# Lookup ids for ScalarE from SBUF by a repeating DMA, and layer 3, fold and second tile rearranged, in an embedding tower

## The diff under test

- The host also hands in the hot ids as 16-bit numbers. One DMA a table writes a row of them to all 128 partitions of `hot_ids_all`; the first is issued by ACT, the others by SyncE ahead of the table's load. ACT's distances read that tile, and PE spreads the ids once a table, for DVE.
- In ORDER layer 3 of tiles 0 and 1 comes ahead of the next Gram product.
- In `fold` the pair of chunks 1 and 3 comes first and signals `pair_folded`; in the pair part of layer 1, PE takes chunks 1 and 2 of all blocks after that signal, and chunk 0 of each block after `folded`.
- WHOLE_TILES goes from 2 to 1: the second tile is gathered and transposed unit by unit, as the last two are.
- y lies in the tile `distance`.

```diff
--- before.py
+++ after.py
...
@@ -50,7 +51,7 @@
 FIRST_HOT = 1 + GATHERED
 WARM_UP = (6, 5)
 TILES = BATCH // P
-WHOLE_TILES = TILES // 2
+WHOLE_TILES = 1
 WIDE = GATHERED % 4
 STREAMED = GATHERED - WIDE
 FIRST_STREAMED = 1 + WIDE
...
@@ -86,9 +87,9 @@
 
 ORDER = (("gram", 0), ("turn", 7), ("gram", 1), ("turn", 8), ("gram", 2), ("turn", 9), ("gram", 3),
          ("gram", 4), ("dense", 0), ("pairs a", 0), ("turn", 10), ("gram", 5), ("pairs b", 0), ("turn", 11), ("gram", 6),
-         ("layer 2", 0), ("turn", 12), ("gram", 7), ("layer 3", 0), ("gram", 8), ("dense", 1), ("pairs a", 1), ("turn", 13),
-         ("gram", 9), ("pairs b", 1), ("turn", 14), ("gram", 10), ("layer 2", 1), ("turn", 15), ("turn", 16), ("gram", 11),
-         ("layer 3", 1), ("turn", 17), ("gram", 12), ("dense", 2), ("pairs a", 2), ("pairs b", 2), ("turn", 18),
+         ("layer 2", 0), ("turn", 12), ("layer 3", 0), ("gram", 7), ("gram", 8), ("dense", 1), ("pairs a", 1), ("turn", 13),
+         ("gram", 9), ("pairs b", 1), ("turn", 14), ("gram", 10), ("layer 2", 1), ("turn", 15), ("turn", 16), ("layer 3", 1), ("gram", 11),
+         ("turn", 17), ("gram", 12), ("dense", 2), ("pairs a", 2), ("pairs b", 2), ("turn", 18),
          ("gram", 13), ("layer 2", 2), ("turn", 19), ("gram", 14), ("layer 3", 2), ("gram", 15), ("dense", 3),
          ("pairs", 3), ("layer 2", 3), ("layer 3", 3))
 
...
@@ -175,7 +177,7 @@
         b2_sb = sb("b2_sb", [P, N2])
         h1 = sb("h1", [P, N1, P])
         h2 = sb("h2", [P, N2, P])
-        y = sb("y", [1, BATCH])
+        y = distance[0:1, 0, :]
         ident = sb("ident", [P, P])
 
         ps_t = psum("ps_t", [P, 2, BANK])
...
@@ -215,6 +218,7 @@
         h2_zeroed = sem("h2_zeroed")
         ident_ready = sem("ident_ready")
         half_folded = sem("half_folded")
+        pair_folded = sem("pair_folded")
         second_copies = sem("second_copies")
         transposed = sem("transposed")
         xt_dve = sem("xt_dve")
...
@@ -306,6 +310,8 @@
                 if i >= 2:
                     sp.wait_ge(lo_ready, i - 1)
                 whole = HOT_P // 16 * 16
+                if i:
+                    sp.dma_start(hot_ids_all[:, i, :], hot_ids_16[i:i + 1].broadcast_to([P, BATCH])).then_inc(act_ids_landed[i], 16)
                 sp.dma_start(table[0:whole, i % 2, :], src[0:whole]).then_inc(table_landed[i % 2], 16)
                 sp.dma_start(table[whole:HOT_P, i % 2, :], src[whole:HOT_P]).then_inc(table_landed[i % 2], 16)
 
...
@@ -391,9 +397,8 @@
 
             def spread_ids(i):
 
-                for e in (1, 0):
-                    pe.matmul(ps_g[0:HOT_P, e, i % 2, :], select[:, i, :], hot_ids_r[:],
-                              start=True, stop=True).then_inc(ids_spread, 1)
+                pe.matmul(ps_g[0:HOT_P, 0, i % 2, :], select[:, i, :], hot_ids_r[:],
+                          start=True, stop=True).then_inc(ids_spread, 1)
 
             def look_up(i):
 
...
@@ -489,15 +494,17 @@
                 def pairs(n, c):
 
                     return pe.matmul(l1_block(t, n), w1p_sb[:, c, n * P:(n + 1) * P], z[:, t % 2, PACKED[c][0], :],
-                                     start=False, stop=(c == FOLDED - 1), skip_group_check=True)
+                                     start=False, stop=(c == 0), skip_group_check=True)
 
                 if t == 0:
                     pe.wait_ge(w1p_landed, 16)
+                pe.wait_ge(pair_folded, (t + 1) * UNITS)
+                for n in blocks:
+                    for c in range(1, FOLDED):
+                        pairs(n, c)
                 pe.wait_ge(folded, (t + 1) * UNITS)
                 for n in blocks:
-                    for c in range(FOLDED):
-                        last = pairs(n, c)
-                    last.then_inc(l1_done, 1)
+                    pairs(n, 0).then_inc(l1_done, 1)
 
             def layer_2(t):
 
...
@@ -572,8 +579,8 @@
                     mask = second_sb[:, masks, None, None].broadcast_to([P, masks.stop - masks.start, QUADS, GPU])
                     return dve.copy_predicated(samples[:, chunks], mask, samples[:, others])
 
+                take(slice(1, 4, 2), slice(2, 4), slice(2, 5, 2)).then_inc(pair_folded, 1)
                 take(slice(0, 1), slice(0, 1), slice(5, 6)).then_inc(half_folded, 1)
-                take(slice(1, 4, 2), slice(2, 4), slice(2, 5, 2))
                 dve.wait_ge(half_folded, n + 1)
                 take(slice(0, 1), slice(1, 2), slice(6, 7)).then_inc(folded, 1)
 
...
@@ -594,7 +601,7 @@
             dve.tensor_tensor(row_numbers[:], streamed_ids[:, 0], streamed_ids[:, 1], ALU.add).then_inc(row_numbers_ready, 1)
             dve.wait_ge(codes_landed, 16)
             for i in range(HOT):
-                dve.wait_ge(ids_spread, 2 * i + 2)
+                dve.wait_ge(ids_spread, i + 1)
                 if i >= 2:
                     dve.wait_ge(looked_up, i - 1)
                 for first, end in HOT_DVE_STEPS:
...
@@ -657,19 +664,20 @@
                 act.copy(hi[:, i % 2, :], table[:, i % 2, :]).then_inc(hi_ready, 1)
 
             act.dma_start(hot_ids_sb[:], hot_ids).then_inc(hot_ids_landed, 16)
+            act.dma_start(hot_ids_all[:, 0, :], hot_ids_16[0:1].broadcast_to([P, BATCH])).then_inc(act_ids_landed[0], 16)
 
             act.wait_ge(h2_zeroed, 1)
             act.activation(h1[:, 0, 0:1], h2[:, 0, 0:1], ACT.Abs)
             act.wait_ge(codes_landed, 16)
             for i in range(HOT):
 
-                act.wait_ge(ids_spread, 2 * i + 1)
+                act.wait_ge(act_ids_landed[i], 16)
                 if i >= 2:
                     act.wait_ge(looked_up, i - 1)
                 if i >= 1:
                     act.wait_ge(hot_act, i)
                 for c in range(HOT_ACT):
-                    last = act.activation(distance[:, c, :], ps_g[0:HOT_P, 1, i % 2, :], ACT.Abs,
+                    last = act.activation(distance[:, c, :], hot_ids_all[0:HOT_P, i, :], ACT.Abs,
                                           bias=codes_sb[:, 1, HOT_DVE + c:HOT_DVE + c + 1])
                 last.then_inc(distances, 1)
                 cut_hi(i)
...
@@ -761,6 +769,7 @@
         "ids": np.concatenate([ids[:, wide].reshape(TILES, P, WIDE).transpose(1, 0, 2).reshape(P, -1), streamed_ids], axis=1),
         "singly_ids": by_unit[:, TILES - 1, STREAMED - 1].reshape(1, P),
         "hot_ids": ids[:, hot].T,
+        "hot_ids_16": np.ascontiguousarray(ids[:, hot].T).view(np.uint16)[:, ::2],
         "codes": np.stack([row_numbers, -row_numbers], axis=1),
         **{f"tbl_{f}": np.asarray(inputs[f"tbl_{f}"]) for f in wide + hot},
         "streamed_table": np.concatenate([np.asarray(inputs[f"tbl_{f}"]) for f in streamed]),
```

More of the change, by code:

```diff
@@ L31 @@
 I32 = mybir.dt.int32
+U16 = mybir.dt.uint16
 ALU = mybir.AluOpType
@@ L139, in slot_tables, with build @@
     return [f for f in range(TABLES) if f not in hot], hot
-def build(nc, r_dense_x, dense_t, ids, singly_ids, hot_ids, codes, second, wide_tables, streamed_table, last_tables, hot_tables, w1_pairs, w1_dense, w2, w3, b1, b2, out):
+def build(nc, r_dense_x, dense_t, ids, singly_ids, hot_ids, hot_ids_16, codes, second, wide_tables, streamed_table, last_tables, hot_tables, w1_pairs, w1_dense, w2, w3, b1, b2, out):
     with ExitStack() as ctx:
@@ L157, in build @@
         hot_ids_sb = sb("hot_ids_sb", [HOT, BATCH], I32)
+        hot_ids_all = sb("hot_ids_all", [P, HOT, BATCH], U16)
         hot_ids_r = sb("hot_ids_r", [P, BATCH], F32R)
@@ L189, in build @@
         hot_ids_ready = sem("hot_ids_ready")
+        act_ids_landed = [sem(f"act_ids_landed_{i}") for i in range(HOT)]
         hot_ids_zeroed = sem("hot_ids_zeroed")
@@ L344, in _ @@
             sp.wait_ge(y_dve, TILES)
-            sp.dma_start(out, y[:]).then_inc(y_stored, 16)
+            sp.dma_start(out, y).then_inc(y_stored, 16)
             sp.wait_ge(y_stored, 16)
@@ L782 @@
             for f in range(STREAMED - BLOCKS, STREAMED)]
-    build(nc, aps["r_dense_x_dram"], aps["dense_t_dram"], aps["ids_dram"], aps["singly_ids_dram"], aps["hot_ids_dram"], aps["codes_dram"], aps["second_dram"],
+    build(nc, aps["r_dense_x_dram"], aps["dense_t_dram"], aps["ids_dram"], aps["singly_ids_dram"], aps["hot_ids_dram"], aps["hot_ids_16_dram"], aps["codes_dram"], aps["second_dram"],
           [aps[f"tbl_{f}_dram"] for f in wide], aps["streamed_table_dram"], last, [aps[f"tbl_{f}_dram"] for f in hot],
```

## What the kernel has to compute

```python
# 26 tables, ids (512, 26), r_dense_x (512, 128)
e = stack([tbl_f[ids[:, f]] for f in range(26)], axis=1)       # (512, 26, 128)
c = concatenate([e, r_dense_x[:, None, :]], axis=1)            # (512, 27, 128)
z = einsum('bfd,bgd->bfg', c, c)[:, triu_i, triu_j]            # 351 products a sample
h = concatenate([z, r_dense_x], axis=1)                        # (512, 479)
h = maximum(h @ W_top1 + b_top1, 0)                            # 512 wide
h = maximum(h @ W_top2 + b_top2, 0)                            # 256 wide
y = h @ W_top3                                                 # (512, 1)
```

## Where the time went without the edit

| | before |
|---|---|
| median of 3 runs | 117.79 us (116.38 to 117.80) |
| profiled execution | 116.26 us |
| its span | 114.4 us |
| PE busy | 104.3 us (91%) |
| PE weight loads busy | 91.0 us (80%) |
| DVE busy | 83.5 us (73%) |
| ACT busy | 87.4 us (76%) |
| GpSimd busy | 71.1 us (62%) |
| DMA | 11.17 MB, mean 98 GB/s |

### Its profile

How to read it: one execution, slowest core, us unless ns; L and a number is a source line. 1 busy time by engine, 2 the same in 40 slices (tenths; PEclk the granted TensorE clock), 3 DMA queues, 4 the chain that set the end, 5 groups by cost and what they waited for, 6 DMA issues and landing times.

```text
span 114.4 us, 2491 instructions
## 1 busy us (share of the span) xinstructions
PE 104.3 (91%) x706; PEld 91.0 (80%) x706; DVE 83.5 (73%) x226; ACT 87.4 (76%) x209; POOL 71.1 (62%) x77
## 2 busy tenths in 40 slices
PE   5999999999999989779599989979999899996692
PEld 5967787787877766779599989869998799985690
DVE  5299979999998991389999664783874971959411
ACT  5399999999999996098965699962998943978031
POOL 2777777678777777777767777776777771000000
PEclk9999999999999999999999999999999999999999
DMA  4894563827254367941211211121121121000000
GB/s 52 249 247 117 159 210 86 228 53 224 84 190 154 121 185 188 353 139 60 60 47 47 75 47 47 56 63 51 48 73 50 46 66 32 0 0 0 0 0 1
DMA packets 6131, 11.17 MB, mean 98 GB/s; under 512 B 2308, under 2 KB 3589, under 8 KB 6118
## 3 DMA queue, kind: packets, MB, share of 16 engines
q1 hardware_dynamic: 3830, 6.35, 18.9%
q0 software_dynamic: 2272, 4.66, 14.7%
q10 hardware_dynamic: 16, 0.02, 0.1%
HBM read 11.01 MB, written 0.00 MB: 96 GB/s over the span
## 4 chain that ended last, share of the span: by engine, by line
PE 36%; ACT 33%; DVE 21%; issue 8%; ACTq 0%; DVEq 0%
DVE z L278 12%; PE ps_g L471 11%; ACT distance L672 10%; PE ps_m L491 7%; ACT onehot L677 7%; ACT hi L657 6%; ACT z L278 5%; PE ps_m L511 5%; DVE z L573 3%; PE ps_m L413 3%; PE ps_t L450 3%; PE ps_t L390 3%; DVE onehot L602 2%; PE ps_m L484 2%; ACT xt L712 1%
## 5 line engine op out<-in xcount | busy, mean ns | idle before, releaser
L278 DVE COPY z<-ps_g 32x56 f32<-32x56 f32 x128 | 33.0, 258 | 12.6 <-PE ps_g L471 11.0
L278 ACT COPY z<-ps_g 32x56 f32<-32x56 f32 x128 | 33.2, 260 | 11.4 <-PE ps_g L471 9.9
L361 POOL DMA_INDIRECT rows<-streamed_table_dram,row_numbers x32 | 32.9, 1028 | 9.8 <-issue 9.8
L379 POOL DMA_INDIRECT rows<-streamed_table_dram,row_numbers x31 | 29.3, 944 | 9.4 <-issue 9.4
L471 PE MATMUL ps_g<-xt 128*128 128x112 f32 x256 | 31.4, 276 | 2.0 <-DVE z L278 1.2
L471 PEld LDWEIGHTS ps_g<-xt 128*128 128x128 f32 x256 | 29.8, 192 | 3.0 <-issue 2.8
L602 DVE TENSOR_TENSOR onehot<-ps_g,codes_sb 125x1024 fp32r<-125x1024 f32 (+1 forms) x16 | 23.0, 1476 | 2.1 <-PE ps_g L395 2.1
L413 PE MATMUL ps_m<-onehot,hi 125*128 125x512 f32 x64 | 18.6, 418 | 0.6 <-DVE onehot L602 0.3
L672 ACT ACTIVATE distance<-ps_g,codes_sb 125x512 f32<-125x512 f32 x24 | 14.8, 697 | 2.2 <-PE ps_g L395 1.8
L413 PE MATMUL ps_m<-onehot,lo 125*128 125x512 f32 x64 | 15.9, 391 | 0.0
L413 PEld LDWEIGHTS ps_m<-onehot,hi 125*128 125x128 f32 x64 | 10.8, 188 | 6.1 <-DVE onehot L602 2.0
(11 more groups left out here) (39 smaller groups left out, 79.6 us busy)
## 6 DMA issues: line engine op xcount, KB each, us to landing
table<-tbl_dram SPq DMA_DIRECT2D x8, 448.0 KB
rows<-streamed_table_dram SPq DMA_DIRECT2D x128, 0.5 KB
rows<-streamed_table_dram,row_numbers POOLq DMA_INDIRECT x63, 2.5
w1p_sb<-w_pairs_dram SPq DMA_DIRECT2D x1, 768.0 KB, 6.6
w_sb<-w_dram SPq DMA_DIRECT2D x1, 512.0 KB
table<-tbl_dram SPq DMA_DIRECT2D x8, 52.0 KB
rows<-r_dense_x_dram SPq DMA_DIRECT2D x1, 256.0 KB, 5.9
w1d_sb<-w_dense_dram SPq DMA_DIRECT2D x1, 256.0 KB
```

Of the source, the lines that this page charges most:

```text
L278: last = copy(dst, src)
L361: pool.indirect_dma_start(out=rows[:, t, f, :], out_offset=None, in_=streamed_table, in_offset=bass.IndirectOffsetOnAxis(ap=row_numbers[:, ...
L379: pool.indirect_dma_start(out=rows[:, t, FIRST_STREAMED + at, :], out_offset=None, in_=streamed_table, in_offset=bass.IndirectOffsetOnAxis ...
```

## Expected

PE, DVE and ACT were taken to share the limit in the lookup stage. From 117.8 us, 0.3 us there and 0.4 from fold split and tile-1 moves, with layer 3 at zero, gave 117.1 us, range 115.4 to 118.7.

## Timing with the edit

Run time went up by 6.0%.

The kernel takes 123.75 us (median of 4 runs, 123.26 to 125.68), before 117.09 us (median of 4, 116.07 to 117.80). The ratio is 1.060 (95% interval 1.053 to 1.068): slower by about 7 us. It is taken without the run of 125.68 us, which fell in a slower state of the chip (granted clock 0.959), so it is not the quotient of the two medians. The profiled execution took 123.77 us, of which the span is 122.0 us; before it was 114.4 us.

A forecast was written before the change was run, and what follows sets the result against it.

The forecast's parts named there:

- the ids' way to ACT: Lookup stage: ACT's distances read ids from SBUF; up to 1.2 us gained, mostly taken back by late ids, 0.3 us kept.
- SyncE's pace: Lookup stage: another issue of about 0.4 us a table on SyncE's back-to-back loads takes back most of the 1.2 us.
- a gain of 1.2 us: Lookup stage: at most 0.3 us of two tables' 9.80 us can go, 1.2 us over eight tables.
- 0.4 us at the start: Start of the lookup stage: DVE starts 0.4 us earlier, after the first spread instead of the second.
- The landing: Lookup stage: an id load lands in 2.0 us, so the last ids, issued near 36.5 us, arrive near 38.6.
- The way to slower: Late ids and tables pace tables from the fourth at SyncE's 5.5 us, h2 waits add 1.5: 120.3 us; slower 0.11.
- PE's waits for h2: Layer 3 moved earlier: PE must wait for h2; zero in sum with y's wait, 1.5 us in the slower case.
- rearrangement: After the lookup stage: layer 3 earlier gives zero, the fold split and cheaper tile-1 moves some 0.4 us.
- the wait for y: PE's wait ahead of the dense product at 75.27 us, removed by earlier layer 3; zero in sum with h2's wait.
- The split of the fold: Fold and pair part of layer 1: with the cheaper tile-1 moves, some 0.4 us gained.
- The cheaper moves of the second tile: Tile 1: moves of 0.51 instead of 0.67 us; with the fold split, some 0.4 us gained.

## Afterwards

### Why the prediction was wrong

The forecast was 117.1 us, 0.7 us under the 117.8 that the kernel before was then known by (its median over four runs is 117.09), in a range of 115.4 to 118.7; measured were 123.75. The main cause of the 7 us is how the ids reach ACT. With the eight ids DMAs taken out and the rest of the change kept, the kernel took 118.16 us against 116.28 before (ratio 1.016 instead of 1.060), and the first Gram product came at 46.98 us instead of 53.26: 6.28 of the 7.6 us that the profiled span grew by. The step that failed is the one on the ids' way to ACT: it said that late ids, at SyncE's pace, take back most of a gain of 1.2 us and leave 0.3. Measured, there was no such gain, and the delivery of the ids cost 6.3.

**The start was left out of the sum.** The forecast gave DVE 0.4 us at the start and asked nothing of ACT's first ids. They are a DMA of 128 KB, issued at 1.38 us beside the loads of two tables and of the second table's ids; its wait on the chain is 5.90 us long, and ACT began at 7.37 us, where it had read the copy in PSUM at 4.66. With the first ids through PSUM again the first Gram product came at 50.76 us, 2.5 us sooner. The other 3.8 of the 6.28 us are the pace of ids and tables, to which the next two steps belong.

**The landing was priced at half of what it was.** The forecast let an id load land in 2.0 us, the time of a load of 68 KB whose rows have addresses of their own. The ids took 4.2 us in the median, because 128 partitions read the same 1 KB: with 128 copies in HBM the same bytes took 2.3 us, the first Gram product came 1.98 us sooner and the kernel took 121.44 us. The Trainium skill, in DMA: Bandwidth & Descriptors, section Anatomy of one DMA, fits a DMA of the GpSimd path as 2.0 us plus bytes over 436 GB/s, an estimate of 2.3 us for 128 KB. The copies agree (2.3 us, on SyncE's path); the repeated row, at 4.2 us, doesn't.

**SyncE's pace was seen and taken for less than it was.** The forecast had the last ids issued at 36.5 us, arriving at 38.6, and let that only take back a gain. By its own figures that is a delay and not a smaller gain: 38.6 is 0.9 us later than the 37.67 at which ACT had begun those distances before. And they were issued at 40.15. The period was nearly right (5.5 us forecast, 5.63 measured, 5.13 before), but it starts from table 3, whose loads wait for table 1's work and came 2.40 us late (11.54 us instead of 9.14); five periods of 0.5 us more added 2.6, where the forecast had 1.3 in all (36.5 against 35.19). Then nothing downstream had slack: from the last table load (40.57 us) the chain runs through load, high part and matmuls to the first Gram product. That the issue alone costs was shown in the kernel before: one more DMA of 64 bytes a table, 0.3 us of issue each, moved the first Gram product by 1.37 us and the time by 1.0% (0.5 to 1.6%). With the copies of the ids issued ahead of SyncE's loop, the period was 5.11 us again, the first Gram product came at 47.74 and the kernel took 118.76 us. The way to slower that the forecast named, late ids and tables at SyncE's pace, was the right mechanism; its 120.3 us lacked the start and the slow landing, and counted 1.5 us for PE's waits for h2, where the whole rearrangement cost 0.7. The Trainium skill says of issuing from several engines, in the same page, section Issuing engines are not separate DMA queues, that the issue time saved is "usually small relative to the DMA itself". It is small here too (0.37 us against a landing of 4.2), and yet it counts, as the loop of row fetches has no slack.

**The gain itself was not there.** The step was that up to 1.2 us were to be had, since an SBUF read should save 0.12 us a distance, taken from the copy of the high part. The three distances took 1.95 us from SBUF as 16-bit numbers and 1.84 from PSUM as float32. Two operations of different size and function had been compared (a distance of 512 elements at 1.84 / 3 us with a copy of 1024 at 0.94), and the rate was read off their difference. The matmul that PE saves and the earlier start of DVE (4.66 us instead of 5.09) are real, but neither shows: with the ids DMAs taken out the first Gram product was at 46.98 us, later than the 46.42 of the kernel whose only change is the rearrangement. ACT never waits for ids there, and has 0.11 us more of distances a table. That this is what eats the two gains is argued from the timelines; no run parts them.

**The rearrangement, forecast as -0.4 us, is +0.7.** Alone it took 117.26 us, ratio 1.008. Layer 3 moved ahead of a Gram product makes PE wait for the last results of layer 2 (h2). That wait was foreseen and set equal to the wait for y that the move removes; it is 1.16 us against 0.71, and the dense part behind starts 0.47 us later. The split of the fold lets the pair part start 0.2 us sooner after the fold's start, but moves all blocks' ends to the last pass, and the last tile loses 0.18 us from fold to layer 2. The cheaper moves of the second tile did not show in the time.

The parts, in us of the profiled span, as the runs take them away one after another: late start 2.5, pace of ids and tables 3.8, ACT's reads from SBUF with the saved spread 0.6, rearrangement 0.7, in all 7.6.

### What to carry to other kernels

A transfer that replaces an on-chip copy must be priced at its first use, beside the loads that are under way then, and not by the landing of another load: here the first took 5.9 us, the median 4.2, the one that the forecast went by 2.0. Where the issuing engine runs back to back, one more issue in its loop delays all later loads by the sum, even one of 64 bytes; put such loads ahead of the loop, which here, with the copies, took 118.76 us where copies in the loop took 121.44 (a part of that is the first load, which then landed sooner). And before moving an operand to speed up an engine, find in the trace the same operation, with the same size, reading from the other place; if there is none, the gain is a guess.

### What the runs showed of the hardware

- A DMA that reads one 1 KB row of HBM for each of 128 partitions landed in 4.2 us (median), and in 2.3 us when each partition had a copy at its own address; the 128 packets of such a load in SyncE's loop went by in 2.4 to 2.8 us, and in 0.6 to 0.9 with copies. The last table's load, issued behind such a load, took 6.1 and 4.7 us until its first use. Seven loads of copies issued in a row by SyncE landed in 5.5 us (median). What inside the memory or the DMA engines does this the runs don't show.
- The first table's ids, 128 KB issued at 1.4 us beside two table loads of 500 KB, landed in 5.9 us (one row repeated), in 5.0 (copies), and in 2.4 (copies, no other ids load between the two tables).
- ACT's `Abs` with a bias over 125 x 512: three take 1.84 us from float32 in PSUM and 1.95 us from 16-bit integers in SBUF. Whether place or type makes the 0.11 us was not run.
- A SyncE issue of 64 bytes to one partition took 0.24 us, that of 128 KB 0.37 us, and the issue right behind the latter 0.42 instead of 0.33 us.
- In the kernel after, PE waited 3.4 us for the first table's high part, and its granted clock was then 0.80 (7.37 to 11.73 us) and 0.84 (to 16.80 us), a mean of the two levels, 2.4 and 1.2 GHz. ACT's distances of table 3 were 2.96 us late there, those of table 1 2.71, so the low clock cost them at most 0.25 us.
- In the last tile PE waits 1.45 us for DVE's fold. Its clock stayed at 1.00 behind that wait in the profiles of five kernels with the rearrangement, and was 0.64 in one, where the way from pair part to layer 2 took 4.80 us instead of 3.16.
